# A pre-norm decoder layer on Trainium2: cross attention four units behind self attention, joint normalisation of both, and jobs of the last residual and of the context in other slots

**Profile.** One profiled execution on the slowest core, in us unless ns is written; L12 is line 12 of the kernel. 1 busy time (PEld: TensorE's weight loads), 2 busy tenths in 40 slices (PEclk: granted clock), 3 DMA queues, 4 the chain that ended last, 5 costly groups with the idle time before them and its releaser, 6 DMA issues. The chain is left out here.

```text
span 1880.3 us, 51463 instructions
## 1 busy us (share of the span) xinstructions
PE 1494.6 (79%) x19716; PEld 1180.1 (63%) x19716; DVE 1606.0 (85%) x2805; ACT 1290.9 (69%) x2198; POOL 917.7 (49%) x891
## 2 busy tenths in 40 slices
PE   0279999999999999999999999875898987000998
PEld 0257888888888888888888888752333432000887
DVE  6668999999999999999999999854885987788786
ACT  0047777777777778777777777754654987687575
POOL 5036777877877777877777878860000000000000
PEclk9799999999999999999999999977999999555999
DMA  3043444444444344444343444212375777674686
GB/s 98 11 116 104 131 112 126 122 115 120 128 115 132 110 121 122 121 120 119 120 124 112 122 129 119 71 50 101 124 267 198 262 272 288 241 261 169 221 314 233
DMA packets 231495, 279.17 MB, mean 148 GB/s; under 512 B 52304, under 2 KB 184672, under 8 KB 231264
## 3 DMA queue, kind: packets, MB, share of 16 engines
q1 hardware_dynamic: 231264, 276.06, 45.5%
HBM read 160.70 MB, written 108.79 MB: 143 GB/s over the span
## 5 line engine op out<-in xcount | busy, mean ns | idle before, releaser
L1008 POOL TENSOR_TENSOR self_p_lo<-self_p,self_p_hi 128x512 f16<-128x512 f32 x256 | 297.2, 1161 | 109.1 <-ACT self_p L734 108.9
L994 POOL TENSOR_TENSOR cross_u<-cross_y,cross_mx 128x480 f32<-128x480 f32 x256 | 252.9, 988 | 136.1 <-DVE cross_mx L861 135.1
L1008 POOL TENSOR_TENSOR cross_p_lo<-cross_p,cross_p_hi 120x512 f16<-120x512 f32 x256 | 297.1, 1161 | 6.5 <-ACT cross_p L734 6.5
L1061 POOL PARTITION_ALL_REDUCE stats<-stats x5 | 1.8, 357 | 458.5 <-DVE stats L1054 445.4
L1608 PE MATMUL bank<-w_down_t,o_hi 128*128 128x256 f16 x384 | 106.0, 276 | 149.2 <-DVE o_lo L1575 148.9
L732 ACT ACTIVATE self_p_hi<-bank 128x512 f16<-128x512 f32 x256 | 152.4, 595 | 84.6 <-PE bank L602 84.5
L1206 PE MATMUL bank<-x_hl,w_gu_t 128*128 128x512 f16 x384 | 150.4, 392 | 55.9 <-DVE x_hl L1319 27.3
L732 ACT ACTIVATE cross_p_hi<-bank,shift 120x512 f16<-120x512 f32 x256 | 179.2, 700 | 16.7 <-PE bank L602 16.3
L847 DVE SCALAR_TENSOR_TENSOR self_u<-bank,self_mx 128x512 f32<-128x512 f32 x256 | 177.0, 691 | 8.9
L842 DVE TENSOR_REDUCE self_mx<-bank 128x4 f32<-128x512 f32 x256 | 174.3, 681 | 9.6 <-PE bank L568 9.0
L734 ACT ACTIVATE cross_p<-bank,shift 120x512 f32<-120x512 f32 x256 | 181.2, 708 | 0.0
(11 more groups left out here) (213 smaller groups left out, 5317.1 us busy)
## 6 DMA issues: line engine op xcount, KB each, us to landing
q_stack<-q_scratch SPq DMA_DIRECT2D x192, 128.0 KB, 2.7
raw_up_scratch<-stage SPq DMA_DIRECT2D x32, 768.0 KB, 3.4
f_up_in<-raw_up_scratch SPq DMA_DIRECT2D x32, 768.0 KB, 4.3
d_up_in<-raw_up_scratch SPq DMA_DIRECT2D x26, 768.0 KB, 6.6
q_scratch<-q_t SPq DMA_DIRECT2D x64, 256.0 KB, 2.7
x_scratch<-x SPq DMA_DIRECT2D x64, 256.0 KB, 2.1
k_blk<-k_scratch SPq DMA_DIRECT2D x192, 64.0 KB, 2.7
raw_gate_scratch<-stage SPq DMA_DIRECT2D x16, 768.0 KB, 3.7
```

The source lines that it names most:

```text
L994: pool.tensor_tensor(C.u[:, r, :].rearrange("p (h n) -> p h n", h=HU), C.y[:, r, :].rearrange("p (h n) -> p h n", h=HU), C.mx[:, r, :].uns ...
L1008: pool.tensor_tensor(att_.p_lo[0:n, kk % 4, :], att_.p32[0:n, kk % 2, :], att_.p_hi[0:n, kk % 4, :], ALU.subtract).then_inc(att_.s_lo, 1)
```

**Old kernel.**

- median of 3 runs: 1882.37 us (1880.41 to 1884.53)
- the profiled execution: 1882.14 us, span 1880.3 us
- busy over the span: PE 79%, DVE 85%, ACT 69%, POOL 49%
- 400 to 1000 us: DVE busy: 285.92 of the first 300 us, 284.80 of the second
- 400 to 1000 us: PE busy: 282.89 and 283.60 us
- 400 to 1000 us: granted TensorE clock: 0.99 and 0.98 of full speed
- 1300 to 1880 us (feed-forward passes): DVE 461.68 us busy of 580 us

**Reference program.**

```python
x = x + self_attn(layernorm(x))               # causal, window of 64 keys
x = x + cross_attn(layernorm(x), ctx_1024)    # 120 keys, mask added to the logits
x = x + ffn(layernorm(x))                     # global abs-max quantisation steps
# both attentions, for each head:
attn = softmax(q @ k.T / 4 + mask)
out  = (attn @ v) @ Wo + bo
```

**Patch.** Cross attention goes from two units behind self attention to four, so that both finish a half of a batch in the same slot (2 and 6). There one reciprocal over both denominators and one product over both halves take the place of two of each; the two PSUM banks become one tensor, and the outputs share one tile and one semaphore. D1 and D2 move from slots 5 and 7 to slots 0 and 1 of the following iteration, D3 from slot 3 to slot 5, X1 from slot 0 to 3, X2 from slot 4 to 7. SP's order follows: the context and the reloaded residual come at the start of an iteration, the cross key store and its reload stand at the end, behind the cross query store and ahead of its reload.

```diff
@@ -70,13 +70,13 @@
 LOAD, PREP, SELF, MID, CROSS, END, LAST = 2, 1, 0, -1, -2, -3, -4
-CROSS_LAG = 2
-JOBS = [["P1", "X1"], ["P3"], ["P2"], ["D3", "B1"], ["X2", "B2"], ["D1"], ["P4", "B3"], ["B4", "D2"]]
+CROSS_LAG = 4
+JOBS = [["P1", "D1"], ["P3", "D2"], ["P2"], ["B1", "X1"], ["B2"], ["D3"], ["P4", "B3"], ["B4", "X2"]]
 ORDER = [j for slot in JOBS for j in slot]
 STAGE = {"P1": PREP, "P2": PREP, "P3": PREP, "P4": PREP, "B1": MID, "B2": MID, "B3": MID, "B4": MID,
-         "X1": MID, "X2": MID, "D1": END, "D2": END, "D3": LAST}
+         "X1": MID, "X2": MID, "D1": LAST, "D2": LAST, "D3": LAST}
 FIRST_IT, LAST_IT = -LOAD, BATCH - 1 - LAST
@@ -113,7 +113,7 @@
-BANK_JOBS = [["P1", "P3", "D3", "X2", "D1", "B3", "D2"], ["X1", "P2", "B1", "B2", "P4", "B4"]]
+BANK_JOBS = [["P1", "P3", "P2", "X1", "D3", "B3", "X2"], ["D1", "D2", "B1", "B2", "P4", "B4"]]
 def job_before(it, job):
@@ -151,7 +151,8 @@
         def sem(name):
             return top.enter_context(nc.semaphore(name))
-        banks = [top.enter_context(nc.psum_tensor(f"bank{n}", [P, 512], F32)) for n in range(8)]
+        psum = top.enter_context(nc.psum_tensor("banks", [P, 8, 512], F32))
+        banks = [psum[:, n, :] for n in range(8)]
         ident = sb("ident", [P, P])
@@ -366,8 +367,6 @@
                 self.p_hi = sb(f"{name}_p_hi", [P, 4, HU * P], F16, a)
                 self.p_lo = sb(f"{name}_p_lo", [P, 4, HU * P], F16, a)
                 self.mx = sb(f"{name}_mx", [P, 2, HU], F32, a)
-                self.den = sb(f"{name}_den", [P, HEADS], F32, a)
-                self.o = sb(f"{name}_o", [P, NT, D], F32, a)
                 self.o_t = sb(f"{name}_o_t", [P, NC, 2, SEQ], F16, a)
                 self.s_scores = sem(f"{name}_scores_done")
                 self.s_max = sem(f"{name}_max_done")
@@ -377,11 +376,21 @@
                 self.s_hi = sem(f"{name}_p_hi_ready")
                 self.s_lo = sem(f"{name}_p_lo_ready")
                 self.s_pv = sem(f"{name}_pv_done")
-                self.s_den = sem(f"{name}_den_ready")
-                self.s_o = sem(f"{name}_o_ready")
         A = Attention("self", SELF, 0, P, 0, 2, 4)
         C = Attention("cross", CROSS, CROSS_LAG, CTX, 1, 3, 5)
+        OUT_BANKS = slice(4, 6)
+        both_o = sb("both_o", [P, NT, 2, D], F32, a)
+        both_den = sb("both_den", [P, 2, HEADS], F32, a)
+        A.o = [both_o[:, t, 0, :] for t in range(NT)]
+        C.o = [both_o[:, 1 - t, 1, :] for t in range(NT)]
+        s_den = sem("denominators_inverted")
+        s_o = sem("weighted_values_normalised")
+        def normalised(att_, b, t):
+            return 2 * (b - att_.stage) + 1 + t if att_ is A else 2 * (b - CROSS + 1) + t
         C.y = sb("cross_y", [P, 2, HU * CTX], F32, a)
         C.s_y = sem("cross_y_ready")
         job_bank = {j: banks[6 + n] for n in range(2) for j in BANK_JOBS[n]}
@@ -461,28 +470,26 @@
                         if it.has(LOAD - 2):
                             sp.wait_ge(LN1.s_done, it.batch(LOAD - 2) + 1)
                         sp.dma_start(x_in[:, it.par(LOAD), :, :], x_d[b]).then_inc(s_x[it.par(LOAD)], 16)
-                    if it.has(SELF):
-                        b = it.batch(SELF)
-                        if it.has(SELF - 1):
-                            sp.wait_ge(s_job["X1"], it.batch(SELF - 1) + 1)
+                    if it.has(MID):
+                        b = it.batch(MID)
+                        if it.has(MID - 1):
+                            sp.wait_ge(s_job["X1"], it.batch(MID - 1) + 1)
                         sp.dma_start(ctx_sb[:, :], ctx_in[b]).then_inc(s_ctx, 16)
                     if it.has(MID):
                         b = it.batch(MID)
                         if it.has(MID - 1):
                             sp.wait_ge(s_got["B2"], it.batch(MID - 1) + 1)
                         sp.dma_start(x_mid[:, :, :], x_d[b]).then_inc(s_xm, 16)
-                    if it.has(END):
-                        b = it.batch(END)
+                    if it.has(LAST):
+                        b = it.batch(LAST)
+                        if it.has(LAST - 1):
+                            sp.wait_ge(s_got["D2"], b)
                         sp.wait_ge(s_x1w, 16 * (b + 1))
                         sp.dma_start(x1_back[:, :, :], x1_d[b]).then_inc(s_x1b, 16)
                     if it.has(PREP):
                         b = it.batch(PREP)
                         sp.wait_ge(s_got["P3"], b + 1)
                         store_parts(k_d[b], k_t, s_kst)
-                    if it.has(LAST):
-                        b = it.batch(LAST)
-                        sp.wait_ge(s_hi["D3"], b + 1)
-                        sp.dma_start(h_d[b], h_t[:, :, :]).then_inc(s_hw, 16)
                     if it.has(PREP):
                         b, par = it.batch(PREP), it.par(PREP)
                         if it.has(PREP - 2):
@@ -495,14 +502,14 @@
                         load_q(q_stack[:, par], q_d[b], s_qstack)
                     if it.has(MID):
                         b, par = it.batch(MID), it.par(MID)
-                        if it.has(MID - 2):
-                            sp.wait_ge(C.s_scores, unit(b - 2, UNITS - 1))
-                        sp.wait_ge(s_got["X2"], b + 1)
-                        store_parts(k2_d[b], k2_t, s_k2st)
                         sp.wait_ge(s_got["B2"], b + 1)
                         sp.dma_start(x1_d[b], x1[:, :, :]).then_inc(s_x1w, 16)
-                        sp.wait_ge(s_k2st, 16 * (b + 1))
-                        load_k(k2_blk[:, par], k2_d[b], s_k2blk)
+                    if it.has(LAST):
+                        b = it.batch(LAST)
+                        sp.wait_ge(s_got["D2"], b + 1)
+                        sp.dma_start(x2_d[b], x2[:, :, :]).then_inc(s_x2w, 16)
+                        sp.wait_ge(s_hi["D3"], b + 1)
+                        sp.dma_start(h_d[b], h_t[:, :, :]).then_inc(s_hw, 16)
                     if it.has(PREP):
                         b, par = it.batch(PREP), it.par(PREP)
                         sp.wait_ge(s_got["P4"], b + 1)
@@ -513,12 +520,12 @@
                         b, par = it.batch(MID), it.par(MID)
                         sp.wait_ge(s_got["B4"], b + 1)
                         store_parts(q2_d[b], q2_t, s_q2st)
-                    if it.has(END):
-                        b = it.batch(END)
-                        sp.wait_ge(s_got["D2"], b + 1)
-                        sp.dma_start(x2_d[b], x2[:, :, :]).then_inc(s_x2w, 16)
-                    if it.has(MID):
-                        b, par = it.batch(MID), it.par(MID)
+                        sp.wait_ge(s_got["X2"], b + 1)
+                        store_parts(k2_d[b], k2_t, s_k2st)
+                        if it.has(MID - 2):
+                            sp.wait_ge(C.s_scores, unit(b - 2, UNITS - 1))
+                        sp.wait_ge(s_k2st, 16 * (b + 1))
+                        load_k(k2_blk[:, par], k2_d[b], s_k2blk)
                         sp.wait_ge(s_q2st, 16 * (b + 1))
                         load_q(q2_stack[:, par], q2_d[b], s_q2stack)
@@ -614,7 +621,7 @@
                     pe.wait_ge(att_.s_hi, unit(b, kk))
                     pe.wait_ge(att_.s_lo, unit(b, kk))
                     if g == 0 and (t or it.has(off - 1)):
-                        pe.wait_ge(att_.s_o, b * NT + t)
+                        pe.wait_ge(s_o, normalised(att_, b, t - 1))
                     for q in range(HU):
                         hd = HU * g + q
                         for j in range(2 if att_ is A else 1):
@@ -637,7 +644,7 @@
                     for c in range(NC):
                         for t in range(NT):
                             last = pe.transpose(bank[:, c * SEQ + t * P:c * SEQ + (t + 1) * P],
-                                                src[:, t, c * P:(c + 1) * P], ident[:, :])
+                                                src[t][:, c * P:(c + 1) * P], ident[:, :])
                     return last
                 def job(it, name):
@@ -666,7 +673,7 @@
                                            slice(0, D), ones16[:, 0, 0:P])
                     elif name in ("B1", "D1"):
                         att_ = A if name == "B1" else C
-                        pe.wait_ge(att_.s_o, NT * (b + 1))
+                        pe.wait_ge(s_o, normalised(att_, b, NT - 1))
                         last = transpose_tiles(bank, att_.o)
                     elif name in ("B2", "D2"):
                         att_ = A if name == "B2" else C
@@ -817,7 +824,7 @@
                             apply_norm(LN1, xn, x_in[:, it.par(LOAD), :, :], it.batch(LOAD), "P1", it.has(LOAD - 1))
                         if k == 5 and it.has(MID):
                             apply_norm(LN2, xn2, x1, it.batch(MID), "B3", it.has(MID - 1))
-                        if k == 1 and it.has(LAST):
+                        if k == 3 and it.has(LAST):
                             apply_norm(LN3, h, x2, it.batch(LAST), "D3", it.has(LAST - 1))
                 act.wait_ge(s_init, 1)
@@ -862,24 +869,31 @@
```

(49 more changed lines are left out.)

**Predicted.** The prediction took VectorE to bind; 5 us of standstill less 0.7 us saved gave 4.3 us in some 30 iterations, 130 us, plus a few us for a longer drain: 2015 us, range 1955 to 2050 us.

**Outcome.** The edit cost 11.7% of the run time.

The changed kernel takes 2101.24 us (2098.84 to 2107.34, 4 runs) against 1881.39 us for the kernel before, timed beside it: a ratio of 1.1171, with a 95% interval of 1.1142 to 1.1199. The profiled execution took 2098.84 us, with a span of 2097.0 us.

A forecast was written before the change was run, and what follows sets the result against it.

The forecast's parts named there:

- a longer drain: At the end of the attention pipeline: a few us more, added to the 130 us of the iterations.
- What bound the kernel: In the steady pipeline VectorE binds, busy about 95% of the time and back to back, with TensorE close behind.
- The chain of transfers: From X2's end through key store, key loads and further loads to the reloaded residual's landing: 12.2 us.
- 5 us of standstill: At D2 in slot 1, VectorE stands still about 5 us per iteration for the reloaded residual; nothing later fills it.
- TensorE hiding up to 1 us: At D2 in slot 1: TensorE's late D2 may hide up to 1 us of VectorE's standstill.
- The saving: Joint normalisation, slots 2 and 6: fewer reciprocals and products save VectorE 0.7 us per iteration, 20 to 25 us in all.
- if the residual came in time: At D2: faster transfers land the reload in time, the 0.7 us saving stays, 1862 us; chance of faster 0.12.
- the net term: Per iteration of the attention pipeline: 5 - 0.7 = 4.3 us lost, in some 30 iterations 130 us.

**Why the prediction was right in direction and too low in size.**

**The main cause.** The time went up by 220 us because VectorE, which works in order, stood still for 186.3 us in 30 waits at D2, the second residual, for the reloaded residual to land. With that reload issued an iteration early and nothing else changed, the kernel took 1911.42 us instead of 2101.24 us. With the reload issued first in its iteration the waits came to 113.8 us and the time to 2022.15 us; with the store and reload of the cross keys moved behind it, to 50.4 us and 1957.59 us. That is about one us of time for each us of wait. The other 30 us or so, left with the early reload, are new waits in the new slots and a longer drain.

**What bound the kernel: right.** The prediction said that VectorE works back to back, with TensorE behind it. VectorE's busy time stayed (1606.0 and 1605.2 us) while the attention part grew by 217 us.

**The chain of transfers: right in kind, but too short.** The prediction put 12.2 us on the chain from the end of X2 (cross keys and values) to the residual's landing, against 7.0 us until VectorE wants the residual, and said 5 us of standstill. VectorE wanted it after 7.15 us. By SP's and VectorE's timelines of 27 iterations (D2 from 236 to 1334 us) the chain took 13.4 us on the mean and the wait was 6.2 us; in 26 of them the chain was longer than the 12.2 us. By its terms, on the mean: 2.3 us until the key store has landed (2.1 had been put), 3.25 us for the six key loads (2.7), 3.3 us for the loads up to the residual's issue (2.85), 4.5 us for the landing (4.6). The terms that were mis-sized are the two of SP's issuing. The rows that were read lay at their short end: in the kernel before, the same six cross key loads took 2.68 us in most iterations but up to 4.30 us.

**TensorE hiding up to 1 us: not seen.** The transfer ended nearly every wait at D2. In the iteration of 742 us TensorE's product for D2 ended at 736.87 us by the profile, 0.2 us after VectorE wanted it and 5.2 us before D2 began.

**The saving: too large.** The prediction put 0.7 us per iteration on the joint normalisation. By start-to-start times it is 2 x (1.26 - 0.99) = 0.54 us. The prediction let nearly the whole of a reciprocal of 248 ns go from each pair, but the one reciprocal of 32 numbers takes 348 ns, 100 ns more than one of 16. With the early reload and two reciprocals and two products side by side again, the kernel took 7.3 us more than with the joint form.

**Left out: new waits of the slots.** The prediction let the saving stay if the residual came in time, and gave 1862 us for it. With the early reload the kernel took 1911.42 us, 35.50 us per iteration against 34.78 us before. VectorE's busy share fell and its idle time rose: 13.1 us in 17 iterations go to waits for ScalarE's copy of X2 in slot 7, behind the two products of B4 (cross query) and X2, 0.77 us each. Before the change there was no such wait at X2. The rows of the kernel before and of the one with the early reload, 400 to 1000 us:

```profile
L904 DVE SCALAR_TENSOR_TENSOR v_lo<-bank,v_hi 120x256 f16<-120x256 f32 x17 | 7.0, 414 | 0.0
...
L916 DVE SCALAR_TENSOR_TENSOR v_lo<-banks,v_hi 120x256 f16<-120x256 f32 x17 | 7.2, 424 | 13.1 <-ACT v_hi L793 13.1
```

On VectorE's timelines of this stretch an iteration waits 1.25 us in all with the early reload and 0.37 us before, which more than eats up the saving of about 0.5 us; another 0.3 us stands in three places where the next instruction starts about 0.1 us later, for a cause that is not shown. Moving X2 to slot 5 made the kernel slower (1957.1 us) and left the wait as it was, so how this part could be won back is not settled.

**The ends.** A few us were given for a longer drain; from the last first residual to the end of the attention part it is 71.6 us against 61.5 us, 10 us.

**The step that failed** is thus the size of the net term: 4.3 us per iteration, where 41.44 - 34.78 = 6.66 us were measured. The standstill was 6.2 us and not 5, as the chain of transfers was 13.4 us long and not 12.2; the new waits of the slots, put at nothing, come to about 1 us (what is left of 6.66 us after 6.2 of standstill and 0.54 of saving); and the saving was 0.54 us and not 0.7. Over 31 intervals the missing 2.36 us are 73 us, which with the longer drain take 2015 us to about 2095 us.

**What to carry to other kernels.**

When jobs are moved to other slots, follow each operand's transfer as well: where its issue stands in the queue's program order, what the issuing engine waits for ahead of it, and how many us lie between that and the consumer. A load whose source has long been ready should be issued as soon as its buffer is free, not at the place of its consumer; the Trainium skill's "DMA: Bandwidth & Descriptors", section "Rules for kernel authors", says to issue a transfer early and wait on its semaphore late, and the trace agrees here, with 190 us for one moved load. A saving of some tenths of a us on the binding engine is only kept if the new order brings no wait of that size.

**What the runs showed of the hardware.**

The reciprocal's cost goes with its numbers far more than the product's: from 16 to 32 numbers per partition it grew from 248 ns (221 ns where two stand side by side) to 348 ns, 6 to 8 ns for each, while the product grew from 425 to 691 ns over 256 numbers, 1.04 ns for each. The Trainium skill's "VectorE: DVE Perf Modes", section "First, the fixed hardware budget", has the reciprocal as an iterative divide with a repeat count of 8, and the trace, with 6 to 8 times the product's time for each number, agrees in order of size. So joining two reciprocals saves little but their fixed part.
